# Mixture of experts at the end of a Perceiver kernel: four slots of split gate/up weights instead of three, and down products two pairs behind the transposes instead of one

**Profile.** One profiled execution on the slowest core, in us unless ns is written; L12 is line 12 of the kernel. 1 busy time (PEld: TensorE's weight loads), 2 busy tenths in 40 slices (PEclk: granted clock), 3 DMA queues, 4 the chain that ended last, 5 costly groups with the idle time before them and its releaser, 6 DMA issues.

```text
span 410.4 us, 14567 instructions
## 1 busy us (share of the span) xinstructions
PE 382.4 (93%) x6055; PEld 303.8 (74%) x6055; DVE 325.6 (79%) x736; ACT 267.1 (65%) x554; POOL 224.4 (55%) x286
## 2 busy tenths in 40 slices
PE   7889989999999999889999999999889988799996
PEld 5557767777677777669999998777778865567775
DVE  7777989998688788766999996786997757866763
ACT  3578888898888888985554543640999445444542
POOL 3466687666566676104755440441199753999800
PEclk9999999999999999999999999999999999999999
DMA  5637741542221110271000008030000193000000
GB/s 163 232 117 236 237 131 48 183 143 72 85 87 37 31 30 4 105 279 57 2 2 1 2 1 347 7 141 2 2 2 2 30 384 159 1 2 2 0 2 26
DMA packets 10832, 34.78 MB, mean 85 GB/s; under 512 B 2192, under 2 KB 7312, under 8 KB 8976
## 3 DMA queue, kind: packets, MB, share of 16 engines
q1 hardware_dynamic: 10624, 33.86, 24.0%
q10 hardware_dynamic: 144, 0.00, 0.0%
HBM read 33.60 MB, written 0.26 MB: 83 GB/s over the span
## 4 chain that ended last, share of the span: by engine, by line
PE 52%; DVE 21%; POOL 10%; issue 9%; ACT 5%; DMA 1%; SPq 0%; DVEq 0%; POOLq 0%; ACTq 0%
PE ps L1895 10%; PE ps L1852 7%; PE ps L1263 6%; PE ps L1245 5%; PE ps L1882 3%; PE ps L974 3%; PE ps L956 3%; PE ps L1865 2%; PE ps L472 2%; POOL sb_halves L1694 2%; PE ps L915 2%; ACT sb_arena L1803 2%; PE ps L922 2%; DVE sb_big L653 2%; POOL sb_uacc L1707 1%
## 5 line engine op out<-in xcount | busy, mean ns | idle before, releaser
L1803 ACT ACTIVATE sb_arena<-ps 128x1024 f32<-128x1024 f32 x128 | 123.8, 1020 | 20.2 <-PE ps L1882 19.3
L1895 PE MATMUL ps<-sb_arena 128*25 128x128 f32 (+1 forms) x2048 | 70.5, 275 | 1.9 <-issue 1.5
L1895 PEld LDWEIGHTS ps<-sb_arena 128*25 128x25 f32 (+1 forms) x2048 | 50.8, 97 | 10.6 <-issue 2.7
L1852 PE MATMUL ps<-sb_halves 128*128 128x512 f32 x192 | 54.0, 417 | 2.3 <-POOL sb_halves L1694 1.4
L562 POOL TENSOR_TENSOR sb_halves<-sb_big,sb_halves 128x256 fp32r<-128x256 f32 x28 | 21.6, 791 | 44.4 <-ACT sb_halves L546 44.4
L1685 POOL TENSOR_TENSOR sb_big<-sb_arena 128x256 f32<-128x256 f32 x30 | 18.7, 624 | 49.0 <-DVE sb_arena L1562 49.0
L1852 PEld LDWEIGHTS ps<-sb_halves 128*128 128x128 f32 x192 | 34.1, 191 | 15.1 <-issue 6.0
L1174 POOL TENSOR_TENSOR sb_mid<-sb_mid 128x512 f32<-128x512 f32 x16 | 21.9, 1378 | 20.3 <-DVE sb_mid L1074 20.2
L1337 ACT ACTIVATE sb_arena<-ps 128x176 f32<-128x176 f32 x40 | 12.5, 318 | 28.5 <-PE ps L1263 28.5
L1882 PE MATMUL ps<-sb_w_ri,sb_arena 32*128 32x128 f16 x1024 | 26.3, 218 | 3.3 <-ACT sb_arena L1803 1.3
L1442 DVE SCALAR_TENSOR_TENSOR sb_arena<-ps,sb_w_q,sb_arena 128x176 f32<-128x176 f32 x40 | 15.4, 395 | 17.5 <-ACT sb_arena L1337 17.3
(11 more groups left out here) (269 smaller groups left out, 930.2 us busy)
## 6 DMA issues: line engine op xcount, KB each, us to landing
sb_arena<-in_ctx SPq DMA_DIRECT2D x32, 128.0 KB, 2.8
sb_mid<-in_w_down SPq DMA_DIRECT2D x1, 3584.0 KB, 12.6
sb_big<-in_w_gu SPq DMA_DIRECT2D x1, 3520.0 KB, 11.8
sb_mid<-in_w_ffn SPq DMA_DIRECT2D x3, 768.0 KB, 4.4
sb_big<-in_w_gu SPq DMA_DIRECT2D x1, 2112.0 KB, 7.5
sb_big<-in_w_q SPq DMA_DIRECT2D x2, 1024.0 KB, 5.1
sb_big<-in_w_k SPq DMA_DIRECT2D x2, 1024.0 KB, 6.6
sb_big<-in_w_v SPq DMA_DIRECT2D x2, 1024.0 KB, 5.5
```

What stands on the lines that cost most here:

```text
L1803: nc.scalar.activation(probs[:, n % P_SLOTS].rearrange("p a g n -> p a (g n)"), ps[:, bank:bank + 2], ACT.Exp, scale=XD ** -0.5).then_inc( ...
L1852: i = T.matmul(ps[:, 7], ctx_half[:, t % 2, c, kt], wkv_half[:, d, kt], start=(n + kt == 0), stop=(n == 2 and kt == KT - 1))
L1895: i = T.matmul(ps[32 * gg:32 * gg + m, 6, j * P:(j + 1) * P], v_sb[:, t % V_SLOTS, 4 * gg + j, head], probs[:, n % P_SLOTS, a, gg], start= ...
```

**Starting point.**

| what | value |
|---|---|
| time, median of 3 | 412.41 us (410.93 to 414.05) |
| the profiled execution | 411.95 us, its span 410.4 us |
| TensorE busy in the span | 382.4 us (93%) |
| VectorE, ScalarE, POOL busy | 325.6, 267.1, 224.4 us |
| expert part, first gate/up matmul to last down matmul | 338.36 to 407.14 us |
| granted clock of TensorE | 0.996 over the span, 1.00 in the expert part |

**Reference program.**

```python
def _L1_ffn_ref(hidden_states, gate_w, expert_gate_up, expert_down, shared_gate_up, shared_down, shared_gate_vec):
    E, K, I, SI = (16, 4, 176, 704)

    def _silu_mul(gu, inter):
        return jax.nn.silu(gu[:, :inter]) * gu[:, inter:]
    x = hidden_states.reshape(-1, H)
    routing_probs = jax.nn.softmax((x @ gate_w.T).astype(jnp.float32), axis=-1)
    topk_w, topk_idx = jax.lax.top_k(routing_probs, K)
    topk_w = topk_w / topk_w.sum(axis=-1, keepdims=True)
    combine = (jax.nn.one_hot(topk_idx, E, dtype=x.dtype) * topk_w[..., None]).sum(1)
    shared = _silu_mul(x @ shared_gate_up.T, SI) @ shared_down.T
    shared = shared * jax.nn.sigmoid(x @ shared_gate_vec.T)
    ...
        h = _silu_mul(x @ w_gu.T, I)
        return (acc + h @ w_d.T * cw[:, None], None)
    ...
    return (shared + sparse).reshape(orig_shape)
```

**Change tried.** The split gate/up weights get a fourth slot (in the space of `w_q4`, which holds attention weights until then), and unit u uses slot u % 4. The fourth unit is scaled by POOL with the first three, its high half is made by ScalarE after the layer norm's statistics, and its low half by POOL, so ScalarE and VectorE prepare each later unit one unit earlier than before. In the loop, `down` runs once three pairs have been transposed instead of two, so it is two pairs behind `turn`.

```diff
--- before.py
+++ after.py
@@ -296,8 +296,9 @@
         pairs = theta[:].bitcast(F16)
         xe_half = pairs[:, 0:1024].rearrange("p (c k n) -> p c k n", c=2, k=KT)
         gu_half = [a.rearrange("p (c k n) -> p c k n", c=2, k=KT) for a in (
-            pairs[:, 1024:2432], pairs[:, 2432:3840], w_q4[:].rearrange("p k n -> p (k n)")[:, 512:1216].bitcast(F16))]
-        FIRST = 3
+            pairs[:, 1024:2432], pairs[:, 2432:3840], w_q4[:].rearrange("p k n -> p (k n)")[:, 512:1216].bitcast(F16),
+            w_q4[:].rearrange("p k n -> p (k n)")[:, 1216:1920].bitcast(F16))]
+        FIRST = SLOTS = 4
 
 
         down_homes = ((w_ri[:].rearrange("p c t n -> p (c t n)").bitcast(F16),
@@ -1260,7 +1261,7 @@
                     if k == 0 and n == 2:
                         turn_x(1)
                     for kt in range(KT):
-                        i = T.matmul(ps[:, 2 + k % 4, 0:2 * EI], xe_half[:, c, kt, b * P:b * P + P], gu_half[u % 3][:, d, kt],
+                        i = T.matmul(ps[:, 2 + k % 4, 0:2 * EI], xe_half[:, c, kt, b * P:b * P + P], gu_half[u % SLOTS][:, d, kt],
                                      start=(n + kt == 0), stop=(n == 2 and kt == KT - 1))
                 i.then_inc(sem("gu_projected"), 1)
                 if k == 0:
@@ -1272,7 +1273,7 @@
                     while turned < DT // 2 and units_of(turned) <= u - 1:
                         turn(turned)
                         turned += 1
-                        if turned >= 2:
+                        if turned >= 3:
                             down(summed)
                             summed += 1
             while turned < DT // 2:
@@ -1286,13 +1287,13 @@
 
         def unit_high(act, u):
 
-            if u >= 3:
-                act.wait_ge(sem("gu_projected"), B * (u - 2))
+            if u >= SLOTS:
+                act.wait_ge(sem("gu_projected"), B * (u - SLOTS + 1))
             else:
                 act.wait_ge(sem("gu_scaled"), u + 1)
             if LATE_GU.start <= ORDER[u] * 2 * EI < LATE_GU.stop:
                 act.wait_ge(sem("late_gu_loaded"), 16)
-            nc.scalar.activation(gu_half[u % 3][:, 0], unit_weights(u), ACT.Copy, scale=1.0 if u < FIRST else W_SCALE
+            nc.scalar.activation(gu_half[u % SLOTS][:, 0], unit_weights(u), ACT.Copy, scale=1.0 if u < FIRST else W_SCALE
                                  ).then_inc(sem("gu_high"), 1)
 
         def pool_scaled_units(pool):
@@ -1306,7 +1307,7 @@
             G = nc.gpsimd
             for u in range(FIRST):
                 pool.wait_ge(sem("gu_high"), u + 1)
-                G.tensor_tensor(gu_half[u % 3][:, 1], unit_weights(u), gu_half[u % 3][:, 0], ALU.subtract
+                G.tensor_tensor(gu_half[u % SLOTS][:, 1], unit_weights(u), gu_half[u % SLOTS][:, 0], ALU.subtract
                                 ).then_inc(sem("first_low"), 1)
             pool.wait_ge(sem("down_loaded"), 16)
             pool.wait_ge(sem("phase_out"), B)
@@ -1321,9 +1322,10 @@
 
         def scalar_experts(act):
             act.wait_ge(sem("gu_loaded"), 16 * 3)
-            for u in range(FIRST):
+            for u in range(FIRST - 1):
                 unit_high(act, u)
             ln_rstd(act, LN_OF["moe"])
+            unit_high(act, FIRST - 1)
             act.wait_ge(sem("logits_taken"), 1)
             nc.scalar.activation(ex[:, :, 16:17], lg[:, :, 16:17], ACT.Exp, scale=-1.0).then_inc(sem("route_exp"), 1)
             act.wait_ge(sem("logits_taken"), 2)
@@ -1420,7 +1422,7 @@
             def unit_low(u):
 
                 dve.wait_ge(sem("gu_high"), u + 1)
-                V.scalar_tensor_tensor(gu_half[u % 3][:, 1], unit_weights(u), W_SCALE, gu_half[u % 3][:, 0], ALU.mult,
+                V.scalar_tensor_tensor(gu_half[u % SLOTS][:, 1], unit_weights(u), W_SCALE, gu_half[u % SLOTS][:, 0], ALU.mult,
                                        ALU.subtract).then_inc(sem("gu_low"), 1)
 
             def low_H(n):
```

**After the run.**

| | before | after |
|---|---|---|
| time, median | 413.37 us (410.93 to 414.36, 5 runs) | 409.17 us (407.22 to 410.30, 5 runs) |
| span of the profiled execution | 410.4 us | 407.7 us |
| expert part: start of the first gate/up matmul to end of the last down matmul | 68.78 us (338.36 to 407.14) | 65.02 us (339.50 to 404.52) |
| TensorE, VectorE, ScalarE, POOL busy | 382.4, 325.6, 267.1, 224.4 us | 381.7, 324.3, 267.5, 228.7 us |

What follows compares the result with a forecast made beforehand. TensorE was taken to set the expert part's pace except near its start, where VectorE is busy 9.54 of 9.93 us. The terms -1.8 - 0.2 - 0.7 - 0.2 = -2.9 us gave 409.5 us, range 407.8 to 411.5 us.

Steps and rivals of the forecast that it cites:

- The long wait ahead of the first down product: TensorE's 1.83 us wait for H's low half; the sixth unit's two products, 1.95 us, fill it almost whole: -1.8 us.
- the next short one: TensorE's 0.18 us wait ahead of the second down product, in the next stretch, goes too: -0.2 us.
- The later short waits: Later expert stretches lose 0.18 us in some 9 us each, over about 46 us: at most -0.9, summed as -0.7 us.
- the last one: Wait of about 0.2 us ahead of the final down product, covered by one more pair: -0.2 us.
- no reordering could win more than these gaps: Expert part from 359.4 us: TensorE busy 9.42 of 9.60 us; only reordering work wins at most those gaps.
- The fourth unit's early split gives nothing more: Expert part: it removes the fourth unit's wait, but TensorE only waits for H instead, so no further gain.
- the earlier split there: Sixth unit's weights are split a unit earlier, so its two products fit the 1.83 us gap almost whole.
- The added work on POOL: One more scaling, 0.88 us, and one more low half, 1.58 us, on POOL; neither lies on the path.
- The strongest way to a slower kernel: Both POOL operations on the path, transposes stalled for HT slots held longer, nothing won: 414.9 us.
- VectorE's 9.54 busy us of 9.93 us: Expert part, 344.1 to 354.0 us: ranking, products into H and low halves of weights share VectorE; TensorE idles 3.01 us.

**Why the prediction was right, and which of its terms were too small.**

**The direction and the main mechanism were right; that the time came out so close was in part luck.** The forecast was 409.5 us, 2.9 us or 0.7% under the 412.41 us that the kernel before had in three runs; measured were 409.17 us and a ratio of 0.990 (0.9856 to 0.9945). The gain was larger than forecast, 3.76 us in the expert part and 4.2 us between the medians, and with two more runs the median before rose to 413.37 us, which hid most of the difference. The main cause is that the down products run one pair of tiles later, so that TensorE no longer stands before the low half of H. With that one line alone the expert part fell from 68.78 to 65.49 us, 3.29 of the 3.76 us that the whole change wins there, and the time from 413.25 to 410.4 us (ratio 0.994, 0.9918 to 0.9962).

**The long wait ahead of the first down product, sized at -1.8 us, with the next short one at -0.2: right as a sum.** TensorE now meets the sixth unit's products there, and has gained 2.03 us by the start of the seventh unit. Two errors cancel in it. By the price found below, the two waits cost 0.17 us each beyond their idle time, 2.35 us in all (an estimate: 1.83 + 0.18 + 2 x 0.17); but the sixth unit's 12 matmuls took 2.22 us in the place of the wait, where they had taken 1.95 us, as the second product still waited for H.

**The later short waits, sized at -0.7 us, and the last one, at -0.2: half of what they were worth.** This is the step that was mis-sized. They gave 1.73 us. The prediction read their cost from TensorE's idle time, 0.16 to 0.18 us each, and held that no reordering could win more than these gaps; it won twice as much. A wait also stops a row of overlapped matmuls: the twelve matmuls of a down product take 1.48 us behind a wait and 1.31 us in a row. So each of the five costs 0.35 us. When the down products were put back to one pair behind once four pairs were transposed, 1.73 us came back (53.20 against 51.47 us from the sixth unit to the end). The Trainium skill, "TensorE: Matmul & The Clock Gate", section "Step-by-step: what each phase is for", says that the drain of one matmul is hidden behind the fill of the next, and shows only where a matmul stands alone. These traces agree: a matmul of 256 columns is recorded with 0.27 us, and in a row they start 0.11 us apart; the difference of 0.16 us is what a wait lays open, and the profile counts it as busy.

**"The fourth unit's early split gives nothing more": right for the fourth unit, and short for the sixth.** TensorE waits for H there instead: the wait of 0.53 us for weights ahead of the fourth unit's first product became one of 0.80 us for H ahead of its second. But without the fourth slot the later down leaves a wait of 0.64 us for the sixth unit's low half, and the expert part is 0.47 us longer. The prediction had counted on the earlier split there without giving it a price of its own. The fourth slot alone wins nothing: 53.10 against 53.11 us from the first down product on, and a whole time 0.3% above before (ratio 1.003, 1.0002 to 1.0057). Its expert part was 1.12 us longer, all of it ahead of the first down product, where POOL began on the down weights 1.4 us sooner and held up one routing step on VectorE for 1.01 us instead of 0.32 us.

**The added work on POOL is off the path: right.** The fourth scaling fell into POOL's idle time, which shrank from 16.98 to 16.23 us: from POOL's first context cast to the first gate/up matmul it is 331.53 us with it and 331.50 us without. The fourth unit's low half ended at 341.8 us and was needed at about 347 us. The strongest way to a slower kernel, both POOL operations on the path and a stall for HT slots, did not occur: from 359.4 us to the last down matmul TensorE has no idle time after the change.

**What the prediction took as given was a cost too.** It read VectorE's 9.54 busy us of 9.93 us as its work. Part of that is standing still for POOL. With POOL's start on the down weights held back behind the routing, the front of the expert part (first gate/up matmul to the eighth product into H, behind the last step of the routing) took 12.70 us instead of 14.25 us, and a step of the routing on 128x32 elements 0.18 us instead of 1.11 us. That kernel paid it back with a wait of 2.96 us for the first down weights, and it had the down products only one pair behind. Its expert part took 69.08 us, against 68.78 us before. Whether a shorter hold together with the later down would win was not tried.

**What to carry to other kernels.**

Price a short wait of TensorE between rows of matmuls by what it does to the length of the next row, not by the idle time alone: here 0.18 us of idle time cost 0.35 us. Where TensorE issues work in order behind a chain through ScalarE and VectorE, putting the dependent products one step later fills the wait with work that is ready, and a further buffer pays only together with that. When an engine looks saturated, compare the same small instruction across runs before calling its time work.

**What the runs showed of the hardware.**

- Some of VectorE's operations on SBUF stand still while POOL works. A multiply of 128x32 elements took 0.19 us with POOL idle, 0.32 us in the trace after the change and 1.01 us in the kernel with four slots and the down products one pair behind; a scalar_tensor_tensor of 128x32 took 0.18 us with POOL idle and 1.11 us otherwise. A cast of 128x16, with one input, took 0.17 us with POOL idle and 0.58 us otherwise. Others were not touched: a reduction of 128x128 to 128x32 took 0.36 us with POOL idle and in the middle of a POOL operation, and VectorE's products into H, which read PSUM, took 0.40 us in all of the traces. The Trainium skill, "SBUF — State Buffer", section "Who interferes with whom", says that VectorE operations with two inputs in SBUF contend with POOL operations that read SBUF, and that the one that comes second is blocked for the whole instruction. The traces agree: the 1.11 us one ends 0.04 us after POOL's operation.
- So the moment at which POOL starts on a load can change the time of another engine. With the down weights landing 11.1 to 12.1 us after their issue the front took 15.26 to 15.94 us, and 14.25 us with 12.6 to 12.7 us. Landing sooner went with a longer front, though not in proportion: the longest front was at 12.1 us. Only POOL's start was varied on purpose, and holding it back behind the routing gave 12.70 us.
